# A two-layer graph network on one core: GpSimd's index columns at fixed places instead of copied in a loop

## The chip, the cores and the metric

The kernel runs on one core of one Trainium2 chip. The metric is the device time of one execution in microseconds (us), median of three runs. A core has five engines that run their own instruction streams and meet only at semaphores: TensorE (PE in the profile, its weight loads PEld), VectorE (DVE), ScalarE (ACT), GpSimd (POOL) and SyncE (SP), and 16 DMA engines that move data for them. The profile is one execution recorded by the hardware profiler.

## The reference, cut to what matters

Both layers gather node rows along 50000 edges, which are sorted by destination, compute something for each edge, and sum it by destination.

```python
edge_index = jnp.stack([src, dst])
# layer 0: mean of messages
m = jax.nn.relu(concat([x[src], x[dst]]) @ W_msg + b_msg)
agg = segment_sum(m, dst, n) / maximum(segment_sum(ones, dst, n), 1.0)[:, None]
h = concat([x, agg]) @ W_upd + b_upd          # then PReLU, batch norm over the nodes
x = layernorm(x + h)
# layer 1: attention with 4 heads, each node also with an edge to itself
x_l, x_r = elu(x @ w_in + b_in) @ w_l + b_l, elu(x @ w_in + b_in) @ w_r + b_r
z = leaky_relu(x_l[src] + x_r[dst] + edge_attr @ w_e, 0.2)
alpha = einsum('ehc,hc->eh', z, att)          # softmax over the edges of one destination
agg = segment_sum(x_l[src] * softmax(alpha), dst, n)
x = layernorm(x + elu(agg + bias_conv) @ w_out + b_out)
```

There are 50000 nodes and 50000 edges, all in float32, with 128 features.

## The kernel before, in words

Nodes and edges are worked on in groups of 512 (`G`), four tiles of 128 (`TILES`); there are 98 groups of either. Five stages follow one another: the first edge pass (L434 to L652, traced from about 117 to 1351 us), a pass over the nodes (to the batch norm's statistics), a second pass over the nodes (which writes `xl` and `xr`), the second edge pass (L968 to L1266, about 2260 to 3600 us), and a last pass over the nodes. Each stage has one program for each engine, built from small functions such as `gather(i, u)`, which do one step for group `g = 2 i + u` in the buffers of number `u` (two of each). `run_stages` (L65) writes an engine's program: at step s it calls, in a given order, every function with its lag, so `(scatter, 4)` works on group s - 4. The first steps and the last are written out; the steps between run in a loop of the engine (`Fori`) whose body holds four of them, with group numbers in registers.

In both edge passes GpSimd's program is, for each step, a `scatter` of an older group and then a `gather` of the newest. A transfer with indices (`indirect_dma_start`) takes its 128 row numbers from one column of a tile in SBUF. All row numbers lie in the tile `idx` (L236): for each group four columns of source rows, four of destination rows and four for the sums. As the group's number is a register in the loop, `gather` copies its eight columns to the small tile `gidx` (L495, second pass L1047) and `scatter` its four to `sidx` (L507, L1059), waits for that copy by a semaphore (`gidx_set`, `sidx_set`), and then starts four transfers (L499 and L514; L1051 and L1064). `gather_wide` (L114) reads a count from the tile `wide` and branches over a rare second gather; its line 122 shows no transfer in this trace. `need` (L56) is a wait; with `gate` given it also counts up a semaphore that nothing waits for.

What the first pass does with a gathered group, step by step: TensorE turns the gathered rows (`turn`, L531), picks the destination rows from a window (`pick_rows`, L542), multiplies (`messages` and `updates`, one group behind) and sums by destination (`sums`, L574 and L576, two groups behind, a chain over the four tiles with ScalarE's `hand_over`, L598). VectorE divides (`average`, L645 and L647); its fourth average of a group releases that group's scatter (`osum_ready`), four groups behind the newest gather. A gather into a buffer waits until TensorE has turned the group before in it. TensorE's order in a step is messages, sums 0, turn, sums 1, pick, sums 2, updates, sums 3 (L579).

In the second pass TensorE adds up `z` from gathered rows and picked rows (`turn`, L1091 and L1093, one group behind the gather), then come maxima, exponents and sums (L1133, L1135, three groups behind), ScalarE writes the results, and the scatter runs five groups behind (L1068).

Of the kernel before, what the change touches and what calls it, by code (L numbers as in the profile page):

```python
# [27 lines left out]
P = 128  # L28
D = 128
HEADS, C = 4, 32  # L30
TILES = 4
# [60 lines left out]


def inv_sqrt_steps(nc, y, v, t):


    newton = [lambda: nc.vector.scalar_tensor_tensor(t, y, -0.5, y, ALU.mult, ALU.mult),  # L97
              lambda: nc.vector.tensor_tensor(t, t, v, ALU.mult),  # L98
              lambda: nc.vector.scalar_tensor_tensor(y, t, 1.5, y, ALU.add, ALU.mult)]  # L99
    return [lambda: nc.vector.tensor_scalar(v, v, EPS, None, ALU.add),  # L100
            lambda: nc.vector.tensor_scalar(t.bitcast(I32), v.bitcast(I32), 1, None, ALU.logical_shift_right),  # L101
            lambda: nc.vector.tensor_scalar(y.bitcast(I32), t.bitcast(I32), -1.0, float(0x5F3759DF), ALU.mult, ALU.add),  # L102
            *newton, *newton, *newton]
# [9 lines left out]

def gather_wide(pool, gate, i, u, table, windows, rows, wide, loaded, wide_in, whole):  # L114


    count = pool.value_load(wide[0:1, bass.ds(i * 2 + u, 1)], min_val=0, max_val=16 * TILES * wide.shape[1])
    with pool.If(count):
        need(pool, loaded[u], (i + 1) * (16 * TILES), gate)
        for k in range(TILES):  # L120
            pool.indirect_dma_start(
                out=windows[u][:, k, 0, :], out_offset=None, in_=table,
                in_offset=bass.IndirectOffsetOnAxis(ap=rows[u][:, 1, k:k + 1], axis=0)).then_inc(wide_in, 16)
        pool.wait_ge(wide_in, count)
    pool.sem_inc(whole, 1)
# [45 lines left out]
def build(nc, x, src_col, dst_col, next_col, dst_row, next_row, prev_row, before_row, ea_row,  # L171
# [30 lines left out]
    with top:  # L202
# [231 lines left out]
        with ExitStack() as ctx:  # L434
            gidx = [sb(f"gidx{u}", [P, 2, TILES], I32, ctx) for u in range(2)]
            sidx = [sb(f"sidx{u}", [P, TILES], I32, ctx) for u in range(2)]
            xe = [sb(f"xe{u}", [P, TILES, D], F32, ctx) for u in range(2)]
# [15 lines left out]

            gidx_set, sidx_set, pos_in = sem("gidx_set"), sem("sidx_set"), sem2("pos_in")
            gathered, scattered, rows_in = sem2("gathered"), sem2("scattered"), sem2("rows_in")
# [31 lines left out]
            def _(pool):  # L487
                def hold(sem_, value):
                    need(pool, sem_, value, gate)

                def gather(i, u):
                    g = i * 2 + u
                    hold(gathered_t[0][u], i)
                    hold(gathered[u], i * (16 * TILES))
                    nc.gpsimd.tensor_copy(gidx[u][:, :, :], idx[:, bass.ds(g, 1), 0:2, :].rearrange("p o j k -> p (o j) k")  # L495
                                          ).then_inc(gidx_set, 1)
                    hold(gidx_set, g + 1)
                    for k in reversed(range(TILES)):
# [469 lines left out]
        with ExitStack() as ctx:  # L968
            gidx = [sb(f"gidxa{u}", [P, 2, TILES], I32, ctx) for u in range(2)]
            sidx = [sb(f"sidxa{u}", [P, TILES], I32, ctx) for u in range(2)]  # L970
            gl = [sb(f"gl{u}", [P, TILES, ROW3], F32, ctx) for u in range(2)]
# [25 lines left out]

            gidx_set, sidx_set, win_in, wide_in, whole = sem("a_gidx_set"), sem("a_sidx_set"), sem2("a_win_in"), sem("a_wide_in"), sem("a_whole")
            gathered, scattered, dst_in, mask_in = sem2("a_gathered"), sem2("a_scattered"), sem2("a_dst_in"), sem2("a_mask_in")
# [38 lines left out]
            def _(pool):  # L1038
                def hold(sem_, value):
                    need(pool, sem_, value, gate)  # L1040

                def gather(i, u):
# [3 lines left out]
                    hold(gathered[u], i * (16 * TILES))  # L1046
                    nc.gpsimd.tensor_copy(gidx[u][:, :, :], idx[:, bass.ds(g, 1), 0:2, :].rearrange("p o j k -> p (o j) k")  # L1047
                                          ).then_inc(gidx_set, 1)
                    hold(gidx_set, g + 1)
                    for k in range(TILES):  # L1050
                        pool.indirect_dma_start(  # L1051
                            out=gl[u][:, k, :], out_offset=None, in_=xl_t,
                            in_offset=bass.IndirectOffsetOnAxis(ap=gidx[u][:, 0, k:k + 1], axis=0)).then_inc(gathered[u], 16)
                    gather_wide(pool, gate, i, u, xr_t, xw, gidx, wide, win_in, wide_in, whole)

                def scatter(i, u):
                    g = i * 2 + u
                    hold(scattered[u], i * (16 * TILES))
                    nc.gpsimd.tensor_copy(sidx[u][:, :], idx[:, bass.ds(g, 1), 2, :].rearrange("p o k -> p (o k)")  # L1059
                                          ).then_inc(sidx_set, 1)  # L1060
                    hold(sidx_set, g + 1)
                    hold(osum_ready[u], i + 1)
                    for k in range(TILES):
                        pool.indirect_dma_start(  # L1064
                            out=sums1, out_offset=bass.IndirectOffsetOnAxis(ap=sidx[u][:, k:k + 1], axis=0),
                            in_=osum[u][:, k, :], in_offset=None, bounds_check=NP - 1, oob_is_err=False).then_inc(scattered[u], 16)

                run_stages(pool, [(scatter, 5), (gather, 0)], EG)  # L1068
                for u in range(2):
# [419 lines left out]
```

## Time and profile before

| | |
|---|---|
| median of three runs | 4268.21 us (4265.42 to 4272.99) |
| the profiled execution, span | 4273.5 us |
| mean granted clock of TensorE, share of 2.4 GHz | 0.794 |
| PE busy | 3418.7 us, 80% of the span |
| DVE busy | 2728.7 us, 64% |
| POOL busy | 2503.4 us, 59% |
| ACT busy | 1223.9 us, 29% |
| POOL, gathers of the first pass, L499 | 392 transfers, mean 977 ns |
| POOL, scatters of the first pass, L514 | 392 transfers, mean 1002 ns |
| POOL, gathers of the second pass, L1051 | 392 transfers, mean 1108 ns |
| POOL, scatters of the second pass, L1064 | 392 transfers, mean 1092 ns |

The profile's execution took a span of 4273.5 us from its first to its last instruction; it is one execution of its own, so its span may stand a few us to either side of the median. A row of the profile tells what an engine did, how long, and what ended the idle time before it; "issue" means that nothing in the trace was waited for. A transfer's row on POOL is the time in which GpSimd makes its descriptors, not that in which the data moves. An engine that is busy for most of a stretch need not be the one that sets its length: which wait ends last in that stretch decides it.

### The profile page before, as it was taken

How to read it: one execution, taken by the hardware profiler on the slowest of the kernel's cores; microseconds unless marked ns; L12 is line 12 of the kernel's file. 1: busy time of each engine (PE TensorE's matmuls, PEld its weight loads, DVE VectorE, ACT ScalarE, POOL GpSimd, SP SyncE). 2: the span in 40 equal slices, each digit the busy share in tenths (PEclk: the TensorE clock that was granted, in tenths of full speed). 3: DMA queues.
4: the chain of work that ended last, by engine and by line, in shares of the span. 5: the costliest groups of instructions: out<-in, count | busy, mean ns of one | idle time of the engine just before them, and what ended most of it. 6: DMA issues, size and time to landing. Idle time of an engine off the chain costs nothing. (4 is left out here: it accounts for less than half of the span.)

```text
span 4273.5 us, 86878 instructions
## 1 busy us (share of the span) xinstructions
PE 3418.7 (80%) x17350; PEld 2603.2 (61%) x17350; DVE 2728.7 (64%) x9778; ACT 1223.9 (29%) x3039; POOL 2503.4 (59%) x3341
## 2 busy tenths in 40 slices
PE   0788889888887996999998988898888886666665
PEld 0566666666665664777776666666666654565655
DVE  1334334343333667888885676666667665999999
ACT  0111111111112444666662111111211111333333
POOL 0566666666664222333335777777777776666665
PEclk9877777787777998999996676766666776777777
DMA  9544444454444895666664444444444443444444
GB/s 257 169 137 146 136 144 138 141 146 137 139 143 127 293 290 186 217 216 221 216 207 134 116 117 113 116 112 113 115 116 117 112 114 93 163 159 160 160 159 132
DMA packets 557287, 665.11 MB, mean 156 GB/s; under 512 B 69555, under 2 KB 325008, under 8 KB 557234
## 3 DMA queue, kind: packets, MB, share of 16 engines
q1 hardware_dynamic: 445842, 527.34, 40.0%
q0 software_dynamic: 58016, 111.44, 9.5%
q10 hardware_dynamic: 53376, 25.77, 2.2%
q14 instruction: 37, 0.30, 0.0%
q8 instruction: 16, 0.26, 0.0%
HBM read 445.97 MB, written 237.84 MB: 160 GB/s over the span
## 5 line engine op out<-in xcount | busy, mean ns | idle before, releaser
L1051 POOL DMA_INDIRECT gl<-xl,gidxa x392 | 434.2, 1108 | 185.2 <-issue 101.2
L1064 POOL DMA_INDIRECT sums<-osuma,sidxa x392 | 427.9, 1092 | 195.6 <-issue 188.4
L514 POOL DMA_INDIRECT sums<-osum,sidx x392 | 392.7, 1002 | 248.1 <-issue 175.7
L499 POOL DMA_INDIRECT xe<-in_x,gidx x392 | 383.0, 977 | 173.2 <-issue 89.3
L825 POOL TENSOR_SCALAR x<-r,ty 128x128 f32<-128x128 f32 x392 | 229.2, 597 | 379.6 <-DVE ty L166 379.6
L645 DVE RECIPROCAL rcnt<-ps_a 128x1 f32<-128x1 f32 x392 | 65.5, 167 | 460.9 <-ACT carry L598 459.4
L1093 PE MATMUL psa_z<-picka,xwa 128*128 128x128 f32 x1568 | 353.7, 370 | 0.0
L1347 PE MATMUL ps_o<-wout,el 128*128 128x128 f32 x784 | 153.8, 357 | 229.9 <-DVE el L1410 229.9
L1093 PEld LDWEIGHTS psa_z<-picka,xwa 128*128 128x128 f32 x1568 | 320.1, 284 | 0.0
L1133 PE MATMUL psa_a<-pay,samea 128*128 128x132 f32 x784 | 238.2, 397 | 90.0 <-ACT osuma L1162 90.0
L542 PE MATMUL ps_x<-pick,xw 128*128 128x128 f32 x1568 | 301.7, 371 | 1.6 <-DVE pick L623 1.6
L1133 PEld LDWEIGHTS psa_a<-pay,samea 128*128 128x128 f32 x784 | 161.0, 255 | 228.0 <-issue 224.3
L1091 PE MATMUL psa_z<-ident,gl 128*128 128x128 f32 x784 | 240.9, 403 | 69.1 <-DMA gl<-xl,gidxa 68.3
L1262 DVE COPY carrya<-psa_a 1x132 f32<-1x132 f32 x392 | 109.0, 278 | 292.5 <-PE psa_a L1135 287.1
L531 PE MATMUL ps_x<-ident,xe 128*128 128x128 f32 x392 | 82.9, 348 | 262.1 <-DMA xe<-in_x,gidx 261.8
L542 PEld LDWEIGHTS ps_x<-pick,xw 128*128 128x128 f32 x1568 | 277.7, 275 | 19.1 <-issue 14.0
L1347 PEld LDWEIGHTS ps_o<-wout,el 128*128 128x128 f32 x784 | 129.6, 250 | 251.1 <-DVE el L1410 251.1
L598 ACT ACTIVATE carry<-ps_a 1x129 f32<-1x129 f32 x392 | 105.5, 269 | 566.5 <-PE ps_a L576 562.7
L1332 POOL TENSOR_TENSOR a<-sn,ff 128x128 f32<-128x128 f32 x392 | 147.3, 405 | 205.5 <-DVE ff L1435 195.5
L1091 PEld LDWEIGHTS psa_z<-ident,gl 128*128 128x128 f32 x784 | 174.5, 275 | 140.2 <-issue 131.4
L1380 ACT ACTIVATE o<-r,ty 128x128 f32<-128x128 f32 x392 | 161.4, 482 | 340.4 <-DVE ty L166 340.4
L1135 PE MATMUL psa_a<-carrs,frowa 1*128 1x132 f32 x784 | 251.3, 410 | 0.6 <-DVE carrs L1254 0.5
(196 smaller groups left out, 8792.6 us busy)
## 6 DMA issues: line engine op xcount, KB each, us to landing
xw<-in_x SPq DMA_DIRECT2D x392, 128.0 KB
xn<-in_x SPq DMA_DIRECT2D x196, 256.0 KB, 3.0
x<-x SPq DMA_DIRECT2D x196, 256.0 KB, 3.0
xwa<-xr SPq DMA_DIRECT2D x392, 128.0 KB
sums<-blank SPq DMA_DIRECT2D x98, 272.0 KB
sn<-sums SPq DMA_DIRECT2D x98, 272.0 KB, 2.7
xl<-xlo SPq DMA_DIRECT2D x98, 264.0 KB, 3.0
ln<-xl SPq DMA_DIRECT2D x98, 264.0 KB, 2.9
```

What stands on the lines that cost most here:

```text
L499: pool.indirect_dma_start(out=xe[u][:, k, :], out_offset=None, in_=x, in_offset=bass.IndirectOffsetOnAxis(ap=gidx[u][:, 0, k:k + 1], axis= ...
L514: pool.indirect_dma_start(out=sums0, out_offset=bass.IndirectOffsetOnAxis(ap=sidx[u][:, k:k + 1], axis=0), in_=osum[u][:, k, :], in_offset ...
L542: last = nc.tensor.matmul(ps_x[1][:, k * P:(k + 1) * P], xw[u][:, k, w, :], pick[u][:, w, k * P:(k + 1) * P], start=w == 0, stop=w == HALV ...
L825: last = nc.gpsimd.tensor_scalar(x1[u][:, k, :], r[u][:, k, :], tiny[u][:, 0, k:k + 1], tiny[u][:, 1, k:k + 1], ALU.mult, ALU.add)
L1051: pool.indirect_dma_start(out=gl[u][:, k, :], out_offset=None, in_=xl_t, in_offset=bass.IndirectOffsetOnAxis(ap=gidx[u][:, 0, k:k + 1], ax ...
L1064: pool.indirect_dma_start(out=sums1, out_offset=bass.IndirectOffsetOnAxis(ap=sidx[u][:, k:k + 1], axis=0), in_=osum[u][:, k, :], in_offset ...
L1091: nc.tensor.matmul(ps_z[u][:, edges], gl[u][:, k, 0:D], ident[:, :], start=False, stop=False)
L1093: last = nc.tensor.matmul(ps_z[u][:, edges], xw[u][:, k, w, :], pick[u][:, w, edges], start=False, stop=k == TILES - 1 and w == HALVES - 1)
L1133: nc.tensor.matmul(ps_a[k][:, 0:ROW3], same[u][:, k, :], pay[u][:, k, :], start=True, stop=False)
L1135: nc.tensor.matmul(ps_a[k][:, 0:ROW3], frow[u][:, k * P:(k + 1) * P], carrs[:, :], start=False, stop=True).then_inc(agg_ps, 1)
L1347: last = nc.tensor.matmul(ps_o[u][:, k * D:(k + 1) * D], el[u][:, k * P:(k + 1) * P], wout[:, :], start=True, stop=True)
L1380: last = nc.scalar.activation(o[u][:, k, :], r[u][:, k, :], ACT.Identity, bias=tiny[u][:, 1, k:k + 1], scale=tiny[u][:, 0, k:k + 1])
```

## The change

`run_flat` takes the place of `run_stages` in GpSimd's programs of both edge passes. It calls the same functions in the same order, but for all 98 groups with numbers that are known when the program is written. The transfers take their columns from `idx`, `gather_wide` reads its count at a fixed place, and `gidx`, `sidx`, their copies, semaphores and waits are left out, as is `gate` in these programs. The other engines' programs stay as they are. The diff of the first pass; in the second the same lines change in the same way (`run_flat(pool, [(scatter, 5), (gather, 0)], EG)`).

```diff
+def run_flat(eng, stages, groups):
+    for s in range(groups + max(lag for _, lag in stages)):
+        for stage, lag in stages:
+            if 0 <= s - lag < groups:
+                stage((s - lag) // 2, (s - lag) % 2)
...
-def gather_wide(pool, gate, i, u, table, windows, rows, wide, loaded, wide_in, whole):
-    count = pool.value_load(wide[0:1, bass.ds(i * 2 + u, 1)], min_val=0, max_val=16 * TILES * wide.shape[1])
+def gather_wide(pool, i, u, table, windows, rows, wide, loaded, wide_in, whole):
+    count = pool.value_load(wide[0:1, i * 2 + u:i * 2 + u + 1], min_val=0, max_val=16 * TILES * wide.shape[1])
     with pool.If(count):
-        need(pool, loaded[u], (i + 1) * (16 * TILES), gate)
+        need(pool, loaded[u], (i + 1) * (16 * TILES))
         for k in range(TILES):
             pool.indirect_dma_start(
                 out=windows[u][:, k, 0, :], out_offset=None, in_=table,
-                in_offset=bass.IndirectOffsetOnAxis(ap=rows[u][:, 1, k:k + 1], axis=0)).then_inc(wide_in, 16)
+                in_offset=bass.IndirectOffsetOnAxis(ap=rows[:, i * 2 + u, 1, k:k + 1], axis=0)).then_inc(wide_in, 16)
...
                 def hold(sem_, value):
-                    need(pool, sem_, value, gate)
+                    need(pool, sem_, value)

                 def gather(i, u):
                     g = i * 2 + u
                     hold(gathered_t[0][u], i)
                     hold(gathered[u], i * (16 * TILES))
-                    nc.gpsimd.tensor_copy(gidx[u][:, :, :], idx[:, bass.ds(g, 1), 0:2, :].rearrange("p o j k -> p (o j) k")
-                                          ).then_inc(gidx_set, 1)
-                    hold(gidx_set, g + 1)
                     for k in reversed(range(TILES)):
                         pool.indirect_dma_start(
                             out=xe[u][:, k, :], out_offset=None, in_=x,
-                            in_offset=bass.IndirectOffsetOnAxis(ap=gidx[u][:, 0, k:k + 1], axis=0)).then_inc(gathered[u], 16)
-                    gather_wide(pool, gate, i, u, x, xw, gidx, wide, win_in, wide_in, whole)
+                            in_offset=bass.IndirectOffsetOnAxis(ap=idx[:, g, 0, k:k + 1], axis=0)).then_inc(gathered[u], 16)
+                    gather_wide(pool, i, u, x, xw, idx, wide, win_in, wide_in, whole)

                 def scatter(i, u):
                     g = i * 2 + u
                     hold(scattered[u], i * (16 * TILES))
-                    nc.gpsimd.tensor_copy(sidx[u][:, :], idx[:, bass.ds(g, 1), 2, :].rearrange("p o k -> p (o k)")
-                                          ).then_inc(sidx_set, 1)
-                    hold(sidx_set, g + 1)
                     hold(osum_ready[u], i + 1)
-                    if isinstance(i, int) and g == 0:
+                    if g == 0:
                         hold(cleared0, 16 * GROUPS)
                     for k in range(TILES):
                         pool.indirect_dma_start(
-                            out=sums0, out_offset=bass.IndirectOffsetOnAxis(ap=sidx[u][:, k:k + 1], axis=0),
+                            out=sums0, out_offset=bass.IndirectOffsetOnAxis(ap=idx[:, g, 2, k:k + 1], axis=0),
                             in_=osum[u][:, k, :], in_offset=None, bounds_check=NP - 1, oob_is_err=False).then_inc(scattered[u], 16)

-                run_stages(pool, [(scatter, 4), (gather, 0)], EG)
+                run_flat(pool, [(scatter, 4), (gather, 0)], EG)
```

## Rows read from the trace of the kernel before

**Rows 1.** The page's first line.
```profile
span 4273.5 us, 86878 instructions
```

**Rows 2.** Groups, POOL, 172.2 to 1323.3 us: count, busy, mean, idle before and releasers.
```profile
L514 POOL DMA_INDIRECT sums<-osum,sidx x368 | 369.0, 1003 | 220.5 <-issue 159.6 <-DVE osum L647 60.9
L499 POOL DMA_INDIRECT xe<-in_x,gidx x369 | 360.3, 976 | 162.9 <-issue 84.4 <-POOL gidx L495 78.4
```

**Rows 3.** The same view of the second pass, 2331.4 to 3556.0 us.
```profile
L1051 POOL DMA_INDIRECT gl<-xl,gidxa x365 | 406.9, 1115 | 173.2 <-issue 95.1 <-POOL gidxa L1047 78.1
L1064 POOL DMA_INDIRECT sums<-osuma,sidxa x364 | 398.1, 1094 | 180.2 <-issue 179.9 <-ACT gk L1147 0.3
```

**Rows 4.** Stretches: length, busy us of PE, PEld, DVE, ACT, POOL, clock, DMA, GB/s.
```profile
172.20:1323.30 1151.10, 985.44 (x4419) 746.71 (x4418) 449.96 (x1199) 214.29 (x552) 767.68 (x921) 0.78 0.48 141
2331.40:3556.00 1224.60, 1066.78 (x5044) 770.69 (x5044) 833.05 (x2477) 238.34 (x919) 869.31 (x911) 0.68 0.42 114
```

**Rows 5.** Timeline of POOL, one group: start, us, engine, instruction, idle before.
```profile
811.22 0.20 POOL L507 COPY sidx<-idx 128x4 int32 x1
812.45 1.01 POOL L514 DMA_INDIRECT sums<-osum,sidx  x1 [1.03 <-issue]
...
817.28 0.23 POOL L495 COPY gidx<-idx 128x8 int32 x1
818.36 1.01 POOL L499 DMA_INDIRECT xe<-in_x,gidx  x1 [0.85 <-POOL gidx L495]
...
822.22 0.94 POOL L499 DMA_INDIRECT xe<-in_x,gidx  x1 [0.31 <-issue]
823.15 0.20 POOL L507 COPY sidx<-idx 128x4 int32 x1
824.91 1.01 POOL L514 DMA_INDIRECT sums<-osum,sidx  x1 [1.55 <-DVE osum L647]
```

**Rows 6.** Waits of PE in either stretch: us in total, times, longest.
```profile
PE ps_x L531 <- DMA xe<-in_x,gidx: 160.9, 62, 5.0
...
PE psa_z L1091 <- DMA gl<-xl,gidxa: 66.6, 27, 4.2
```

**Rows 7.** Timeline of POOL in the second pass, two copies one written-out group apart.
```profile
2331.44 0.19 POOL L1059 COPY sidxa<-idx 128x4 int32<-128x4 int32 x1
...
2343.56 0.19 POOL L1059 COPY sidxa<-idx 128x4 int32<-128x4 int32 x1
```

**Rows 8.** Timeline of PE and DVE, first pass: turns and last averages.
```profile
751.01 0.66 PE L531 MATMUL ps_x<-ident,xe 128*128 128x128 f32 x4 [2.91 <-DMA xe<-in_x,gidx]
...
757.19 0.35 DVE L647 TENSOR_SCALAR osum<-ps_a,rcnt 128x128 f32<-128x128 f32 x1
...
801.95 1.11 PE L531 MATMUL ps_x<-ident,xe 128*128 128x128 f32 x4 [2.81 <-DMA xe<-in_x,gidx]
...
810.78 0.35 DVE L647 TENSOR_SCALAR osum<-ps_a,rcnt 128x128 f32<-128x128 f32 x1
...
823.62 0.35 DVE L647 TENSOR_SCALAR osum<-ps_a,rcnt 128x128 f32<-128x128 f32 x1
...
825.77 0.44 PE L531 MATMUL ps_x<-ident,xe 128*128 128x128 f32 x2
```

**Rows 9.** Short stretches, columns as in rows 4.
```profile
641.07:656.16 15.09, 15.09 (x49) 11.21 (x48) 4.84 (x13) 2.36 (x6) 9.52 (x13) 0.50 0.35 104
751.01:762.68 11.67, 8.38 (x49) 6.11 (x49) 5.10 (x13) 2.36 (x6) 8.00 (x10) 1.00 0.60 160
801.95:811.13 9.18, 9.18 (x43) 7.76 (x43) 2.25 (x8) 1.41 (x4) 6.80 (x8) 0.69 0.39 109
722.40:725.80 3.40, 0.38 (x3) 0.39 (x4) 1.41 (x4) 0.01 (x1) 2.00 (x4) 1.00 0.77 250
725.80:739.40 13.60, 13.60 (x45) 10.05 (x43) 3.80 (x10) 1.62 (x5) 9.22 (x12) 0.50 0.38 113
2592.21:2607.61 15.40, 14.62 (x56) 10.32 (x56) 7.82 (x26) 2.67 (x10) 10.99 (x13) 0.50 0.44 112
```

More of the change, by code:

```diff
@@ L434, in build @@
         with ExitStack() as ctx:
-            gidx = [sb(f"gidx{u}", [P, 2, TILES], I32, ctx) for u in range(2)]
-            sidx = [sb(f"sidx{u}", [P, TILES], I32, ctx) for u in range(2)]
             xe = [sb(f"xe{u}", [P, TILES, D], F32, ctx) for u in range(2)]
@@ L452, in build @@
             ps_a = [pb(f"ps_a{k}", ctx=ctx) for k in range(TILES)]
-            gidx_set, sidx_set, pos_in = sem("gidx_set"), sem("sidx_set"), sem2("pos_in")
+            pos_in = sem2("pos_in")
             gathered, scattered, rows_in = sem2("gathered"), sem2("scattered"), sem2("rows_in")
@@ L968, in build @@
         with ExitStack() as ctx:
-            gidx = [sb(f"gidxa{u}", [P, 2, TILES], I32, ctx) for u in range(2)]
-            sidx = [sb(f"sidxa{u}", [P, TILES], I32, ctx) for u in range(2)]
             gl = [sb(f"gl{u}", [P, TILES, ROW3], F32, ctx) for u in range(2)]
@@ L996, in build @@
             WE, WM, WC = 0, TILES * HEADS, 2 * TILES * HEADS
-            gidx_set, sidx_set, win_in, wide_in, whole = sem("a_gidx_set"), sem("a_sidx_set"), sem2("a_win_in"), sem("a_wide_in"), sem("a_whole")
+            win_in, wide_in, whole = sem2("a_win_in"), sem("a_wide_in"), sem("a_whole")
             gathered, scattered, dst_in, mask_in = sem2("a_gathered"), sem2("a_scattered"), sem2("a_dst_in"), sem2("a_mask_in")
@@ L1039, in hold @@
                 def hold(sem_, value):
-                    need(pool, sem_, value, gate)
+                    need(pool, sem_, value)
                 def gather(i, u):
@@ L1046, in gather @@
                     hold(gathered[u], i * (16 * TILES))
-                    nc.gpsimd.tensor_copy(gidx[u][:, :, :], idx[:, bass.ds(g, 1), 0:2, :].rearrange("p o j k -> p (o j) k")
-                                          ).then_inc(gidx_set, 1)
-                    hold(gidx_set, g + 1)
                     for k in range(TILES):
@@ L1052, in gather @@
                             out=gl[u][:, k, :], out_offset=None, in_=xl_t,
-                            in_offset=bass.IndirectOffsetOnAxis(ap=gidx[u][:, 0, k:k + 1], axis=0)).then_inc(gathered[u], 16)
-                    gather_wide(pool, gate, i, u, xr_t, xw, gidx, wide, win_in, wide_in, whole)
+                            in_offset=bass.IndirectOffsetOnAxis(ap=idx[:, g, 0, k:k + 1], axis=0)).then_inc(gathered[u], 16)
+                    gather_wide(pool, i, u, xr_t, xw, idx, wide, win_in, wide_in, whole)
                 def scatter(i, u):
@@ L1058, in scatter @@
                     hold(scattered[u], i * (16 * TILES))
-                    nc.gpsimd.tensor_copy(sidx[u][:, :], idx[:, bass.ds(g, 1), 2, :].rearrange("p o k -> p (o k)")
-                                          ).then_inc(sidx_set, 1)
-                    hold(sidx_set, g + 1)
                     hold(osum_ready[u], i + 1)
@@ L1064, in scatter @@
                         pool.indirect_dma_start(
-                            out=sums1, out_offset=bass.IndirectOffsetOnAxis(ap=sidx[u][:, k:k + 1], axis=0),
+                            out=sums1, out_offset=bass.IndirectOffsetOnAxis(ap=idx[:, g, 2, k:k + 1], axis=0),
                             in_=osum[u][:, k, :], in_offset=None, bounds_check=NP - 1, oob_is_err=False).then_inc(scattered[u], 16)
-                run_stages(pool, [(scatter, 5), (gather, 0)], EG)
+                run_flat(pool, [(scatter, 5), (gather, 0)], EG)
                 for u in range(2):
```

## The prediction

> **What bounds the kernel now.** I read, in this order, the span [rows 1], the table of GpSimd's instruction groups in each edge pass, the clock of both stretches, GpSimd's timeline of one group, the waits of TensorE, and last a table of short stretches with the granted clock. The two edge passes are the only stages that the change touches, so I cut a steady stretch out of each: 172.2 to 1323.3 us (92 groups in 1151.1 us, 12.51 us a group) and 2331.4 to 3556.0 us (91 groups in 1224.6 us, 13.46 us) [rows 2 to 4]; the counts are those of the scatters over four. Together they are 2376 of the span's 4273.5 us.
>
> In the first pass GpSimd never rests [rows 5]: copy of the scatter columns at 811.22, first scatter at 812.45, copy of the gather columns at 817.28, first gather at 818.36, last gather until 823.16, next copy at 823.15. That is 11.93 us for a group, and the mean of 12.51 is this chain plus the waits for the averages, 60.9 us in 32 of 92 groups [rows 2]. So GpSimd paces it. TensorE waits for the gathers, 160.9 us, though its mean granted clock there is only 0.78 [rows 4, 6]. The second pass looks the same from GpSimd: its waits for other engines there are next to nothing [rows 3], and TensorE waits 66.6 us for gathers [rows 6].
>
> **What the change removes from GpSimd's chain.** Ahead of the first gather stand 818.36 - 817.28 = 1.08 us, the copy and a wait for it; between two transfers with no copy between them there are 0.30 us (0.31 ahead of the last gather) [rows 5]. That saves 0.78 us. On the scatter's side it is 812.45 - 811.22 = 1.23 us, against 0.30: 0.93 us. GpSimd's floor falls by 1.71 us a group. From the groups' sums it is (369.0 + 360.3)/92 = 7.93 us of transfers and 8 x 0.30: **10.33 us** in the first pass, and (406.9 + 398.1)/91 = 8.85 + 2.40 = **11.25 us** in the second [rows 2, 3].
>
> **What it adds and moves.** Every group now has its own instructions. The waits are against constants, the index arithmetic and the counter `gate` vanish; all this is sequencer work, and it lies beside transfers: a copy starts in the very moment in which the last gather ends, although the load of `wide`, the branch and a wait stand between them [rows 5]. I cost it at nothing; the cover is the four transfers ahead, about 5 us, and if it is gone a released transfer starts 0.94 us late, as the scatter at 824.91 does after its average ended at 823.62 + 0.35 [rows 5, 8]. No step changes its order on GpSimd, and no other queue is touched; behind a scatter that waits for its average stand the same four gathers as before, and TensorE waits for those. Reading the index from `idx` instead of a small tile isn't in the trace; the nearest rows are the two kinds of transfer, 1003 and 976 ns [rows 2], so I take nothing and allow 8 x 0.027 = 0.2 us either way. Fetching straight-line code is not measured either, but the first groups of the second pass are already written out, and one of them took 2343.56 - 2331.44 = 12.12 us [rows 7] against 11.93 in a loop [rows 5]: I take nothing and allow 0.2 us either way.
>
> **What is late next, first pass.** The floor isn't reached, because GpSimd stands in a ring of two groups. A gather lands, TensorE turns it (801.95), the sums and averages of two groups earlier follow (until 810.78 + 0.35 = 811.13), that releases a scatter, then come four scatters and four gathers, and the last gather lands for the turn at 825.77 [rows 5, 8]. The pieces: turn to average p = 9.18 us there; release to start 0.94; first scatter to end of the last gather 823.16 - 812.45 = 10.71, after the change 0.78 less, 9.93; landing 825.77 - 823.16 = 2.61. p follows TensorE's clock: 9.18 at a granted 0.69, and 757.19 + 0.35 - 751.01 = 6.53 at 1.00 [rows 8, 9]. On the line between them the pass's mean clock of 0.78 [rows 4] gives 8.41. Before: (8.41 + 0.94 + 10.71 + 2.61)/2 = 11.34 us, less than GpSimd's own 11.93, so the copies are felt. After: (8.41 + 0.94 + 9.93 + 2.61)/2 = **10.95 us**, more than 10.33, so the ring takes over and 0.6 of the 1.71 us is lost to it, while the waits of 60.9 us are inside the ring's sum already. Saving (12.51 - 10.95) x 92 = **143 us**. Bounds: all at the upper clock the ring gives 10.0 and the floor of 10.33 holds (201 us); with p at 9.18 it is 11.34 (108 us).
>
> **Second pass.** There the rings are long (the sums run three groups behind), and TensorE itself is late. A group at the lower clock takes it 15.40 us, 14.62 of them busy [rows 9]; over the stretch it waits 66.6/91 = 0.73 us a group for gathers [rows 6]. With gathers always in time and nothing else altered it needs 13.46 - 0.73 = 12.73 us, which is above GpSimd's 11.25. I take 12.6, a little less, as fewer idle stretches should leave the upper clock a little more often (an estimate; no row prices it). Saving (13.46 - 12.6) x 91 = **78 us**. Bounds: 0, if the clock falls as far as the wait is worth, and 201 us at GpSimd's floor.
>
> **The clock** is the term that decides between bounds. In the first pass a wait for a gather is followed by the lower level: in 722.4 to 725.8 us TensorE was busy for 0.38 of 3.40 us, and in the next 13.6 us it was busy throughout at a granted 0.50, that is 1.2 GHz [rows 9]. Then a group costs 15.09 us against 8.38 us of work at the upper level [rows 9]. So earlier gathers may return more than the waits themselves. In the second pass a group at 0.50 has 14.62 of 15.40 us busy and keeps the lower level nevertheless [rows 9]. The Trainium skill, "TensorE: Matmul & The Clock Gate", part 1, has it that a busy TensorE is given 2.4 GHz and an idle one 1.2 GHz. By that rule alone the gathers' waits would be all that holds the clock down, and the first rival below would be the likeliest; the first pass agrees with it, the stretch of 14.62 us doesn't.
>
> **The rivals.** (1) *The clock rises and GpSimd's floors hold.* For it: the drop after an idle TensorE [rows 9]. Against it: TensorE low though busy, and that at the floor it would again idle 10.33 - 8.38 = 1.95 us a group. (12.51 - 10.33) x 92 + (13.46 - 11.25) x 91 = 402 us: 3866 us. (2) *The clock gives most of it back:* shorter waits, but more of them; p near 9.5, so 11.5 us in the first pass, and 13.2 in the second: 93 + 24 = 117 us, 4151 us. (3) *It doesn't do what it says:* the pauses of 0.85 and 1.03 us ahead of a first transfer belong to the waits on semaphores that stay, and only the copies themselves go, 0.23 + 0.20 us [rows 5]: 0.43 x 183 = 79 us, 4189 us. Against it: the wait that makes the pause is the one for the copy, and with transfers queued ahead nothing is left to be late. (4) *Slower: TensorE stays at the lower clock in the second pass.* Then a group there costs 15.40 us [rows 9], 1.94 x 91 = 177 us more; with 143 us won in the first pass the sum is 34 us, 4302 us. It decides from 13.46 + 143/91 = 15.03 us a group on. Against it: the mean clock there is 0.68 now [rows 4], with TensorE idle for longer than it will be.
>
> **How the numbers follow.** The profiled execution's span of 4273.5 us is 5.3 us above the median of the runs, 4268.2; the savings come off the median. 143 + 78 = 221, so **4047 us**. Chances: the forecast 0.55, with a range of its own from 3985 to 4105; rival 1 0.15; rival 2 0.14; rival 3 0.07; no change to speak of, for reasons that I don't see, 0.04; rival 4 0.05. From 3890 to 4160 lie the forecast, nearly all of rival 2 and some two thirds of rival 1, which need not reach both floors. About 0.2% is what a measurement can tell from no change here: faster 0.91, same 0.04, slower 0.05.
>
> **What would show it.** In the changed kernel's profile the four copies are gone, and pauses between transfers at the borders of a scatter or gather are 0.30 us unless another engine is named. In the first pass GpSimd's waits for the averages grow well above 60.9 us, at some 11 us a group; if they shrink, the ring was wrong, and rival 1 is on. TensorE's wait for gathers in the first pass falls below 160.9 us and the clock rises above 0.78. In the second pass TensorE's wait for gathers is nearly gone, and GpSimd waits for TensorE; a clock below 0.68 there would mean rival 2 or 4. A transfer of well over 1.0 us in the first pass, or pauses without a releaser every few groups, would mean that reading `idx` or fetching code costs what I put at nothing. The other stages must keep their times.

## The result, and the profile after

The changed kernel takes **4090.08 us** (median of 4 runs, 4078.05 to 4103.65), the kernel before, run beside it, 4270.60 us: a ratio of 0.958, 95% interval 0.956 to 0.961. That is 180 us saved, where 221 us were forecast, and 4047 us as the time. The profiled execution's span stands close to the median, as it did before [rows 1]:

```profile
span 4090.4 us, 84258 instructions
```

A steady stretch of each edge pass, columns as in [rows 4]. The first holds 84 groups from scatter to scatter, the second 90 (both counted by GpSimd's scatters), so a group takes 979.35/84 = 11.66 us instead of 12.51, and 1106.59/90 = 12.30 us instead of 13.46. With 92 and 91 groups, as the forecast has them, that is 78 + 106 us. From the first gather to the last scatter the first pass now takes 1158.1 us instead of 1237.1, the second 1216.3 instead of 1327.5. The stretch between them is 7 us longer, what follows is as long as before, and the span became 183 us shorter: the gain lies in the two passes and nowhere else. The granted clock rose from 0.78 to 0.83 and from 0.68 to 0.71:

```profile
240.22:1219.57 979.35, 839.24 (x4031) 635.28 (x4031) 409.59 (x1093) 195.86 (x504) 668.59 (x672) 0.83 0.52 151
2254.72:3361.31 1106.59, 1019.10 (x4971) 734.96 (x4971) 811.84 (x2439) 229.74 (x900) 761.70 (x720) 0.71 0.45 125
```

GpSimd's groups of instructions in the same stretches answer to [rows 2, 3]. There are no copies to wait for. In the first pass the waits for the averages grew from 51.4 us (28 groups of the same 84 in the kernel before) to 105.2 us (37 groups). In the second GpSimd, which waited for next to nothing, waits 90.8 us for TensorE and 54.9 us for ScalarE:

```profile
L514 POOL DMA_INDIRECT sums<-osum,idx x336 | 342.7, 1020 | 207.7 <-DVE osum L647 105.2 <-issue 102.5
L502 POOL DMA_INDIRECT xe<-in_x,idx x336 | 325.9, 970 | 102.4 <-issue 99.4 <-DVE osum L647 3.0
...
L1056 POOL DMA_INDIRECT sums<-osuma,idx x360 | 394.4, 1096 | 157.2 <-issue 102.4 <-ACT osuma L1154 54.9
L1046 POOL DMA_INDIRECT gl<-xl,idx x360 | 367.3, 1020 | 187.7 <-PE psa_z L1085 90.8 <-issue 85.2 <-ACT osuma L1154 11.6
```

GpSimd's timeline of one group of the first pass, against [rows 5]: the border from scatter to gather, which held a copy and 0.85 us, is now 0.30 us like any other (812.95 is the first gather), and so is the border to a scatter whose average is ready (818.01):

```profile
807.64 1.02 POOL L514 DMA_INDIRECT sums<-osum,idx  x1 [1.07 <-DVE osum L647]
...
811.66 0.98 POOL L514 DMA_INDIRECT sums<-osum,idx  x1 [0.30 <-issue]
812.95 0.99 POOL L502 DMA_INDIRECT xe<-in_x,idx  x1 [0.30 <-issue]
...
818.01 1.02 POOL L514 DMA_INDIRECT sums<-osum,idx  x1 [0.30 <-issue]
```

TensorE's longest waits (total, times, longest), the first pass and then the second, against [rows 6]. In the first the gathers are nearly as late as they were, 134.6 us against 149.2 in the same 84 groups of the kernel before. In the second no wait for a gather is left, and the largest is for ScalarE's factors:

```profile
PE ps_x L531 <- DMA xe<-in_x,idx: 134.6, 50, 5.3
...
PE psa_a L1125 <- ACT osuma L1154: 70.7, 81, 1.0
```

So the signs named ahead of the result are there: copies gone at 0.30 us, waits for averages up, TensorE's gather wait down a little in the first pass and gone in the second. What missed is the size of either pass: 78 us instead of 143, and 106 instead of 78.

**The ring, on the chip.** The forecast let the first pass go by a ring of two groups, with 8.41 + 0.94 + 9.93 + 2.61 us for two. Here are two neighbouring turns of the changed kernel, as in [rows 8]: TensorE's turn and VectorE's last average, GpSimd's first scatter and last gather, and the turn that this gather feeds; then turn, average and scatter of the group between.

```profile
738.07 1.03 PE L531 MATMUL ps_x<-ident,xe 128*128 128x128 f32 x4 [3.14 <-DMA xe<-in_x,idx]
...
747.39 0.35 DVE L647 TENSOR_SCALAR osum<-ps_a,rcnt 128x128 f32<-128x128 f32 x1
...
748.64 1.02 POOL L514 DMA_INDIRECT sums<-osum,idx  x1 [2.75 <-DVE osum L647]
...
757.81 0.95 POOL L502 DMA_INDIRECT xe<-in_x,idx  x1 [0.30 <-issue]
...
761.22 0.65 PE L531 MATMUL ps_x<-ident,xe 128*128 128x128 f32 x4 [3.50 <-DMA xe<-in_x,idx]
```

```profile
749.33 0.66 PE L531 MATMUL ps_x<-ident,xe 128*128 128x128 f32 x4
...
755.52 0.35 DVE L647 TENSOR_SCALAR osum<-ps_a,rcnt 128x128 f32<-128x128 f32 x1
...
759.07 1.02 POOL L514 DMA_INDIRECT sums<-osum,idx  x1 [0.30 <-issue]
```

The first turn: p = 747.74 - 738.07 = 9.67 us, start of the scatter 0.90, scatter to end of the last gather 10.12, landing 761.22 - 758.76 = 2.46; 23.15 us for two groups, 11.58 each, against 11.66 measured. The second has p = 755.87 - 749.33 = 6.54 us, and its scatter doesn't wait (0.30). The two rings of odd and even groups run side by side, and in these two turns it is the one with the long p that GpSimd waits for. The clock makes the difference. Short stretches, columns as in [rows 4], for these two p, and then for one group each of the second pass:

```profile
738.06:747.74 9.68, 9.67 (x42) 8.05 (x43) 2.25 (x8) 1.41 (x4) 6.00 (x7) 0.65 0.34 97
749.32:755.86 6.54, 6.54 (x43) 5.33 (x43) 3.36 (x11) 1.80 (x6) 5.02 (x6) 1.00 0.54 167
2635.70:2651.10 15.40, 14.62 (x57) 10.32 (x56) 8.89 (x28) 2.61 (x10) 7.85 (x8) 0.50 0.39 101
2466.29:2477.18 10.89, 9.93 (x56) 7.33 (x55) 9.02 (x28) 2.50 (x10) 8.45 (x8) 0.81 0.47 139
```

The forecast took p at the pass's mean clock. Its price at a given clock was right: 9.67 at 0.65 and 6.54 at 1.00 lie near the line through [rows 9], which has 9.52 and 6.53 there. But few groups stand near the mean: the 51 of 84 above a clock of 0.75 take 10.65 us, the 33 below it 13.21, and the ring closes through those. The second pass is split in the same way: at the lower level a group takes TensorE up to 15.40 us, and the group at 0.81 takes 10.89 us, which is GpSimd's chain there, (394.4 + 367.3)/90 + 8 x 0.30 = 10.86 us. Over the 90 groups, the 30 below a clock of 0.55 take 14.07 us and the others 11.41; 11 of the 30 take 15.40 us, in unbroken runs of four, two and five. In the kernel before the level made no such difference: 13.09 us below 0.55 and 13.63 above.

### The profile page after: what moved, and what is told of

It is laid out like the page before. It is cut to its first block and busy times, and to the rows that moved or that the text cites. A ratio compares the mean times of both kernels' runs of the same rounds, so it can differ in the third digit from the quotient of the medians.

```text
span 4090.4 us, 84258 instructions
## 1 busy us (share of the span) xinstructions
PE 3298.0 (81%) x17350; PEld 2508.7 (61%) x17350; DVE 2722.9 (67%) x9778; ACT 1219.2 (30%) x3039; POOL 2363.8 (58%) x2948
## 5 line engine op out<-in xcount | busy, mean ns | idle before, releaser
L514 POOL DMA_INDIRECT sums<-osum,idx x392 | 399.4, 1019 | 260.2 <-DVE osum L647 142.7
L1046 POOL DMA_INDIRECT gl<-xl,idx x392 | 400.0, 1020 | 228.2 <-PE psa_z L1085 106.9
L1056 POOL DMA_INDIRECT sums<-osuma,idx x392 | 429.1, 1095 | 176.0 <-issue 110.9
L502 POOL DMA_INDIRECT xe<-in_x,idx x392 | 380.4, 970 | 235.3 <-issue 231.3
L1085 PE MATMUL psa_z<-picka,xwa 128*128 128x128 f32 x1568 | 337.9, 357 | 0.0
L1085 PEld LDWEIGHTS psa_z<-picka,xwa 128*128 128x128 f32 x1568 | 303.5, 270 | 0.0
L542 PE MATMUL ps_x<-pick,xw 128*128 128x128 f32 x1568 | 280.4, 352 | 2.1 <-DVE pick L623 1.3
L542 PEld LDWEIGHTS ps_x<-pick,xw 128*128 128x128 f32 x1568 | 258.2, 258 | 18.5 <-issue 11.8
L1145 ACT ACTIVATE zba<-psa_z,cols 128x512 f32<-128x512 f32 x98 | 67.4, 687 | 644.5 <-PE psa_z L1085 644.5
L1083 PE MATMUL psa_z<-ident,gl 128*128 128x128 f32 x784 | 229.5, 386 | 0.6 <-DVE picka L1181 0.6
```

The costliest lines, as they stand in the source:

```text
L502: pool.indirect_dma_start(out=xe[u][:, k, :], out_offset=None, in_=x, in_offset=bass.IndirectOffsetOnAxis(ap=idx[:, g, 0, k:k + 1], axis=0 ...
L514: pool.indirect_dma_start(out=sums0, out_offset=bass.IndirectOffsetOnAxis(ap=idx[:, g, 2, k:k + 1], axis=0), in_=osum[u][:, k, :], in_offs ...
L542: last = nc.tensor.matmul(ps_x[1][:, k * P:(k + 1) * P], xw[u][:, k, w, :], pick[u][:, w, k * P:(k + 1) * P], start=w == 0, stop=w == HALV ...
L1046: pool.indirect_dma_start(out=gl[u][:, k, :], out_offset=None, in_=xl_t, in_offset=bass.IndirectOffsetOnAxis(ap=idx[:, g, 0, k:k + 1], axi ...
L1056: pool.indirect_dma_start(out=sums1, out_offset=bass.IndirectOffsetOnAxis(ap=idx[:, g, 2, k:k + 1], axis=0), in_=osum[u][:, k, :], in_offs ...
L1083: nc.tensor.matmul(ps_z[u][:, edges], gl[u][:, k, 0:D], ident[:, :], start=False, stop=False)
```

## The experiments

The numbers per group and the clocks below are those of the same stretches as above, 84 and 90 groups, cut at the first transfer of a scatter. In the changed kernel they are 11.66 us (0.83) and 12.30 us (0.71); in the kernel before, cut at the same groups, 12.48 (0.78) and 13.46 (0.68).

### Which part of the edit makes the gain

**Written out, copies kept.** Only `run_stages` becomes `run_flat`.

```diff
-                run_stages(pool, [(scatter, 4), (gather, 0)], EG)
+                run_flat(pool, [(scatter, 4), (gather, 0)], EG)
```

> The kernel before with GpSimd's programs of both edge passes written out for all groups, but the columns still copied and waited for. My theory: only the copy and its wait were in GpSimd's chain, the loop's own work was hidden; groups stay at 12.5 and 13.4 us, total 4270 us (4255 to 4285). Rival: the written-out program itself (no loop, constants in the waits) brought the gain; then about 4090 us.

Measured: 4275.42 us, ratio 0.999 (0.996 to 1.001); 12.48 and 13.47 us a group. Writing the program out is worth nothing by itself. The copy ahead of a gather costs what it did in the loop, 0.22 + 0.88 us (GpSimd's timeline, first pass):

```profile
815.94 0.22 POOL L503 COPY gidx<-idx 128x8 int32<-128x8 int32 x1
817.04 1.01 POOL L507 DMA_INDIRECT xe<-in_x,gidx  x1 [0.88 <-POOL gidx L503]
```

**Loops and copies kept, the copies a step ahead.** Both copies stand between the scatters and the gathers of the step before, so that no transfer stands right behind the wait for its own copy.

```diff
-                run_stages(pool, [(scatter, 4), (gather, 0)], EG)
+                run_stages(pool, [(scatter, 5), (columns_out, 4), (columns_in, 0), (gather, 1)], EG)
```

> The kernel before, loops kept, but the columns of a gather and a scatter are copied one step earlier, between the four scatters and the four gathers, so that no transfer waits for a copy. My theory: what counts is the wait; the two copies of 0.2 us stay on GpSimd and lengthen the first pass's ring of two groups by 0.4 us, so 11.9 us a group there and 12.3 in the second pass, 4112 us (4095 to 4135). Rival (the written-out program brought the gain): 4270 us, or a little less.

Measured: 4132.78 us, ratio 0.969 (0.955 to 0.982); 11.88 (0.82) and 12.71 us (0.68). The numbers per group are from the longer of its two executions, 4157 us. So the pause behind the copies is the larger part of the gain, and it could be had in a loop. About 43 us are left between this and the changed kernel (with so wide an interval that is rough), though the borders, 0.49 and 0.30 us where nothing else is waited for, are only some 0.2 us a group longer. This kernel keeps the counters, too; what those cost comes next.

**No copies, but the counter kept.** In the kernel before, each wait of these programs counts up `gate` when it is through. The forecast put the disappearance of this counter at nothing.

```diff
                 def hold(sem_, value):
-                    need(pool, sem_, value)
+                    need(pool, sem_, value, gate)
```

> The changed kernel with no copies, but with the counter on `gate` put back behind each wait of GpSimd's programs in both passes. With transfers queued ahead these instructions run beside them: pauses between transfers stay at 0.30 us, and the time within 10 us of the changed kernel's 4090 us. If a counter costs what the pause behind a copy's wait cost, 0.6 us ahead of each first transfer, GpSimd's chain is 1.2 us a group longer, 4150 to 4200 us.

Measured: 4140.08 us (4121.33 to 4180.39), ratio 0.967 (0.962 to 0.971), which just doesn't touch the changed kernel's interval: of the 180 us, 50 by the medians and 36 by the ratios belong to the counter. Neither expectation holds. The pauses between transfers stay at 0.30 us, as the first said, and still the time rose. It rose where GpSimd waits. TensorE's last picks of a group and the gather that they release, in the changed kernel and then in this one:

```profile
2581.56 0.63 PE L1085 MATMUL psa_z<-picka,xwa 128*128 128x128 f32 x2
...
2582.47 0.99 POOL L1046 DMA_INDIRECT gl<-xl,idx  x1 [2.29 <-PE psa_z L1085]
```

```profile
2592.00 0.64 PE L1085 MATMUL psa_z<-picka,xwa 128*128 128x128 f32 x2
...
2593.69 1.35 POOL L1046 DMA_INDIRECT gl<-xl,idx  x1 [4.21 <-issue]
```

From 2582.19 to 2582.47 are 0.28 us, from 2592.64 to 2593.69 are 1.05 us. Wherever GpSimd stood idle for over 1.2 us ahead of such a gather it is the same: 0.27 to 0.28 us in all 34 cases of the changed kernel, 1.00 to 1.07 us in all 48 of this one. With nothing queued ahead the counters stand bare. There are three of them, as `gather` has two more waits behind the one for TensorE in the second pass; together they cost 0.77 us. In 45 of the 48 cases the profile no longer names TensorE as the releaser, but "issue". The first pass takes 11.79 us (0.81), where the scatter behind an average starts 0.92 us late, hardly later than the 0.90 without the counter; the second takes 13.02 us (0.65). There are more groups at the lower clock there: 43 of 90 are below 0.55, against 30. These two lengths are those of the profiled execution, at 4180 us the longest of the four and 40 us above their median, so they show where the time goes and overstate how much.

### Where in the first pass a copy costs

**The gather's copy put back**, in both passes.

```diff
+                    nc.gpsimd.tensor_copy(gidx[u][:, :, :], idx[:, g, 0:2, :]).then_inc(gidx_set, 1)
+                    hold(gidx_set, g + 1)
```

The transfers then read `gidx` again (not shown).

> The changed kernel with only the gather's copy of its index columns and the wait for it put back, in both passes (0.78 us a group of GpSimd's time). If the first pass goes by the ring of two groups, the copy stands inside it: 0.78/2 = 0.39 us a group, with 92 groups 36 us; in the second pass GpSimd now waits for TensorE and hides it: near 4126 us. If GpSimd's chain were still the limit in both passes: 0.78 x 183 = 143 us, near 4233 us.

Measured: 4139.47 us, ratio 0.970 (0.966 to 0.974); 11.83 (0.83) and 12.74 us (0.67). The total is near the first theory's 4126 us, and yet the run doesn't speak for it, as the edit put back much less than was meant: the pause behind the copy is 0.27 us, not 0.85. The border costs 0.48 us instead of 0.30. For 0.18 us the two theories stand 0.09 us a group apart in the first pass, too little to be told by its 0.17.

```profile
807.11 0.22 POOL L503 COPY gidx<-idx 128x8 int32<-128x8 int32 x1
807.60 1.01 POOL L506 DMA_INDIRECT xe<-in_x,gidx  x1 [0.27 <-POOL gidx L503]
```

**The same with the counter behind the copy's wait**, as the kernel before has it:

```diff
-                    hold(gidx_set, g + 1)
+                    need(pool, gidx_set, g + 1, gate)
```

> As e6_after_gather_copy, where the pause from the last scatter to the first gather came out at 0.48 us instead of the 1.05 of the kernel before, now with the counter on `gate` behind the wait for the copy, as the kernel before has it. If the dear part of a copy is the instruction that stands between its wait and the transfer, the pause is 1.05 us again, 0.75 above the changed kernel's 0.30. In the first pass it then stands inside the ring: above the 11.89 us a group of e7_after_scatter_copy, which put back the same time outside the ring, 11.95 to 12.1 us; in the second 12.5 to 12.9 us: near 4165 us. If ring and place don't matter, the first pass has e7's 11.89 us; if GpSimd's chain were the limit throughout, 12.4 us, and 4230 us.

Measured: 4195.92 us (4171.84 to 4217.51), ratio 0.983 (0.978 to 0.989); 12.11 (0.82) and 12.79 us (0.69), about as the expectation has it, in the shortest of the four executions; the median is 31 us above the 4165. One counter brings the pause back whole:

```profile
805.55 0.21 POOL L503 COPY gidx<-idx 128x8 int32<-128x8 int32 x1
806.62 1.01 POOL L506 DMA_INDIRECT xe<-in_x,gidx  x1 [0.86 <-POOL gidx L503]
```

**The scatter's copy put back**, ahead of the wait for the average. Two waits stand behind this copy, its own and that for the average, and where the average is ready the pause is 0.85 us without any counter (the first two lines below). Whether it is the second wait that makes it isn't shown: in the changed kernel a scatter starts 0.90 us behind its average though that wait is its last and no counter follows, while a gather starts 0.28 us behind TensorE with two more waits between.

```diff
+                    nc.gpsimd.tensor_copy(sidx[u][:, :], idx[:, g, 2, :]).then_inc(sidx_set, 1)
+                    hold(sidx_set, g + 1)
                     hold(osum_ready[u], i + 1)
```

> The changed kernel with only the scatter's copy of its index columns and the wait for it put back, in both passes (0.93 us a group of GpSimd's time). It stands ahead of the wait for the average, so by the ring theory it costs nothing where GpSimd waits for that average, which is in about half the groups, and at most 0.93 us in the others: 0 to 43 us in the first pass, nothing in the second, 4090 to 4133 us. If GpSimd's chain were still the limit in both passes: 0.93 x 183 = 170 us, near 4260 us.

```profile
811.85 0.19 POOL L512 COPY sidx<-idx 128x4 int32<-128x4 int32 x1
812.88 1.43 POOL L518 DMA_INDIRECT sums<-osum,sidx  x1 [0.85 <-POOL sidx L512]
...
823.25 0.19 POOL L512 COPY sidx<-idx 128x4 int32<-128x4 int32 x1
825.46 1.01 POOL L518 DMA_INDIRECT sums<-osum,sidx  x1 [2.02 <-DVE osum L651]
```

Measured: 4144.40 us, ratio 0.971 (0.966 to 0.977); 11.89 (0.82) and 12.58 us (0.69). In the first pass this is +0.23 us a group, inside the 0 to 0.47 that the ring allowed, and half of the 0.45 that the same 0.75 us cost inside the ring (12.11 us), each from one profiled execution. The lines show why: where the scatter waits for its average anyway (825.46), the copy lies under that wait. Sorted by the granted clock, the 51 groups above 0.75 take 11.36 us instead of the 10.65 of the changed kernel, and the 33 below it take 12.71 instead of 13.21. For the second pass the expectation of no cost was wrong, in this run and in the one with the gather's copy alone: GpSimd's waits for TensorE there lie in the groups at the lower clock, and don't hide what GpSimd does in the others.

### The ring cut open

Four buffers for the averages instead of two, which VectorE fills in turn (its program is adapted, not shown), and the scatter five groups behind. The gathers of a group then stand behind an average that is one group older, and the ring closes over three groups.

```diff
-            osum = [sb(f"osum{u}", [P, TILES, D], F32, ctx) for u in range(2)]
+            osum = [sb(f"osum{u}", [P, TILES, D], F32, ctx) for u in range(4)]
...
-                run_flat(pool, [(scatter, 4), (gather, 0)], EG)
+                run_flat(pool, [(scatter, 5), (gather, 0)], EG)
```

> The changed kernel, but in the first pass four buffers for the averaged sums instead of two, and GpSimd scatters five groups behind instead of four. A group's last gather then no longer stands behind the average of two groups earlier: the ring turn, average, scatter, gather, turn closes over three groups instead of two. If this ring sets the first pass of the changed kernel (11.66 us a group), 23.28 us over three groups is 7.8 us, so GpSimd's own chain of 10.3 to 10.6 us holds: with 98 groups some 100 to 130 us less, near 3980 us, and the clock of the first pass rises above 0.83. If TensorE at its mixed clock sets it, little is gained: 11.4 to 11.7 us a group, 4065 to 4095 us. The second pass keeps its 12.3 us a group either way.

Measured: 4001.35 us (3980.72 to 4029.04), ratio 0.937 (0.932 to 0.943); 10.49 (0.90) and 12.32 us (0.70). The ring is shown to be what held the first pass: GpSimd waits for no average any more, and its chain alone, (348.2 + 327.8)/84 + 2.40 = 10.45 us, is the length of a group (the stretch, columns as in [rows 4], then GpSimd's groups, first pass):

```profile
234.54:1115.34 880.80, 776.56 (x4024) 585.61 (x4023) 408.78 (x1090) 193.99 (x503) 675.99 (x672) 0.90 0.58 167
```

```profile
L533 POOL DMA_INDIRECT sums<-osum,idx x336 | 348.2, 1036 | 102.4 <-issue 95.4 <-DMA xe<-in_x,idx 4.0 <-DVE osum L666 3.0
L521 POOL DMA_INDIRECT xe<-in_x,idx x336 | 327.8, 976 | 102.4 <-issue 98.7 <-DVE osum L666 3.7
```

The clock rose with it, without any other edit, and groups at a low clock cost no more than others: 10.4 us below 0.75, 10.5 above. The edit also frees VectorE from waiting for the scatter of two groups earlier, but no such wait shows in the changed kernel's first pass.

### The clock

**Unused matmuls in the kernel before.** TensorE multiplies values that nobody reads, three times ahead of the wait for a gather in the first pass and twice at two places of a step in the second. The waits for the tiles that these matmuls write stand ahead of them (not shown).

```diff
+                    for _ in range(3):
+                        nc.tensor.matmul(ps_x[0][:, 0:256], ident[:, :], dstf[:, 0:256], start=True, stop=True)
                     pe.wait_ge(gathered[u], (i + 1) * (16 * TILES))
```

> The same added matmuls in the kernel before. My theory: GpSimd's chain of 11.95 us in the first pass and about 13.4 in the second paced it, so a high clock brings little: the waits for averages of the first pass go, 0.5 us a group, about 4220 us (4195 to 4265), and the distance to the changed kernel with the same matmuls is GpSimd's 1.7 us and more in each of 196 groups, some 330 us. Rival: TensorE's clock paced the kernel before as well; then the time falls to some 4100 us or less.

Measured: 4264.84 us, ratio 0.998 (0.996 to 1.001); 12.33 (0.90) and 13.46 us (0.82). The gain of some 50 us that was expected of this run didn't come, and that is the best evidence for the first step of the prediction: a clock that rises from 0.78 to 0.90 and from 0.68 to 0.82 moves the kernel before by nothing that can be measured, as GpSimd sets its pace (columns as in [rows 4], 84 and 90 groups):

```profile
247.48:1283.10 1035.62, 913.09 (x4536) 683.97 (x4536) 411.07 (x1091) 194.34 (x504) 707.03 (x840) 0.90 0.50 142
2325.80:3537.09 1211.29, 1112.73 (x5676) 792.70 (x5675) 816.13 (x2438) 233.58 (x900) 864.74 (x900) 0.82 0.43 114
```

**The same in the changed kernel.**

> The changed kernel with matmuls whose results are not used on TensorE: three of 256 columns ahead of its wait for a gather in the first pass, two at the same place and two ahead of the sums in the second. They fill idle time, so that the clock can stay at 2.4 GHz. My theory: the clock is what keeps the groups above GpSimd's floors of 10.33 and 11.25 us; with a clock near 1.0 the passes come to about 10.5 and 11.5 us a group, 3890 us (3860 to 3940). Rival: the ring and TensorE's order are too long at either clock; the clock rises but the time stays at 4090 us or grows by the added matmuls (about 1.7 and 2.2 us a group at 2.4 GHz).

Measured: 3895.25 us, ratio 0.913 (0.910 to 0.916). With the clock at its upper level in both passes (columns as in [rows 4]), a group takes 894.04/84 = 10.64 and 1011.41/90 = 11.24 us:

```profile
231.80:1125.84 894.04, 824.65 (x4540) 609.01 (x4540) 413.26 (x1094) 194.36 (x505) 673.97 (x672) 1.00 0.58 165
2152.74:3164.15 1011.41, 941.22 (x5717) 664.68 (x5715) 809.32 (x2450) 240.36 (x909) 792.01 (x720) 1.00 0.51 137
```

So once the copies are gone, a high clock is enough to bring both passes to GpSimd's floors, and the same matmuls that moved the kernel before by some 5 us, less than can be measured, are worth 195. The Trainium skill, "TensorE: Matmul & The Clock Gate", part 1, has a busy TensorE at 2.4 GHz and an idle one at 1.2; this run agrees with it, while the group of 14.62 us busy in 15.40 at 0.50, above, doesn't.

**One matmul fewer at each place.**

> As e3_after_busy_pe, with fewer of the added matmuls that serve no purpose but to keep TensorE at work: two instead of three ahead of the wait for a gather in the first pass, one instead of two at either place in the second. If the upper clock needs only that no wait stands bare, the time stays near 3895 us with a clock of 0.99 in both passes; if the amount of work matters, the clock falls back toward 0.83 and 0.71 and the time lies between 3920 and 4090 us.

Measured: 4005.09 us, ratio 0.937 (0.933 to 0.940); 11.61 (0.87) and 11.38 us (0.88). With these the clock doesn't hold, as the second expectation had it. In the first pass the ring is back at its old length; in the second most of the gain stays. The first pass:

```profile
241.31:1216.79 975.48, 898.61 (x4373) 673.13 (x4372) 413.33 (x1094) 194.90 (x505) 669.86 (x672) 0.87 0.53 152
```

**Both remedies**, four buffers and the unused matmuls, and then the matmuls in the second pass alone.

> e5_after_four_sums (four buffers in the first pass) and the added matmuls of e3_after_busy_pe, which serve no purpose but to keep TensorE at work, together. If GpSimd's transfers and their pauses are the limit of both passes once neither the ring nor the clock is: 10.45 us a group in the first pass and 11.2 in the second, that is 0.15 x 98 less than e3 measured (3895), near 3880 us. If the four buffers gave their gain by another way than the ring, the two gains add: 3895 - 90 = near 3805 us.

> As e9_four_sums_busy, with the added matmuls in the second pass alone. With four buffers GpSimd sets the first pass at either clock (10.49 us a group at 0.90 in e5), so the clock there is worth nothing any more: within 10 us of e9_four_sums_busy, near 3885 us. If the lower clock still cost something in the first pass, it is above e9 by more than 15 us.

Measured: 3869.93 us, ratio 0.905 (0.902 to 0.907), and 3880.21 us, ratio 0.907 (0.904 to 0.910). The gains don't add; both runs sit on GpSimd's floors. Their first passes take 883.86/84 = 10.52 us at a clock of 1.00, and 881.01/84 = 10.49 us at 0.88:

```profile
233.10:1116.96 883.86, 822.37 (x4545) 606.60 (x4543) 414.93 (x1096) 194.31 (x505) 678.94 (x672) 1.00 0.59 168
```

```profile
234.56:1115.57 881.01, 787.41 (x4033) 593.09 (x4032) 410.36 (x1093) 195.11 (x504) 676.18 (x673) 0.88 0.58 168
```

With the ring open the clock is worth nothing in the first pass, and it isn't the mean clock that opens it: at 0.87 with the ring closed, a few lines above, a group took 11.61 us, at 0.88 with the ring open 10.49. The two are the fastest kernels of this study, 220 and 210 us below the changed one, and their intervals overlap.

## Why the prediction was right and where it was off

**GpSimd paced the kernel before:** right. Raising TensorE's clock there changed nothing (4264.84 us).

**The copies cost 0.78 and 0.93 us a group:** right in size, since all borders came out at 0.30 us. What in them was dear was not looked into. On the gather's side it is neither the copy nor its wait, but the counter that stands between that wait and the transfer: the pause is 0.27 us with the wait alone and 0.86 with the counter behind it. On the scatter's side the pause of 0.85 us came back without a counter, and what makes it stays open. The rival by which these pauses belonged to the waits that stay is out, as the pauses went.

**The first pass goes by a ring of two groups, 10.95 us:** the mechanism is shown (the four buffers took it away, 10.49 us; 0.75 us inside the ring cost about twice what they cost outside), but the term p was mis-sized. It was taken at the mean clock, 8.41 us. Over the 53 of 94 steps in which the scatter directly followed its average, the pieces are 9.12 + 0.90 + 10.29 + 3.04 = 23.35 us (means over these steps, paired as in the ring above), 11.68 a group. p is 0.71 too low in the forecast, transfers and landing 0.36 and 0.43 (the landing is 2.74 us in the 45 steps in which TensorE stood waiting for it; in the others its own work came first); half of the sum is the missing 0.7 us. The bound given for p = 9.18, 11.34 us (its terms give 11.33), was too narrow as well: p reaches 11.02 us in one of these steps, at a clock of 0.51.

**Transfers from `idx` and code fetched straight cost nothing:** right. The transfers take 1020 and 970 ns against 1003 and 976, and a written-out program with copies takes 4275.42 us. It is this run that shows it; the forecast's own row for it set a group of the second pass [rows 7] against one of the first.

**The counter costs nothing under its cover:** wrong, some 35 to 50 us. Its cover was named, the transfers ahead, and a price for the case without it, but not that the change itself takes the cover away: where GpSimd comes to wait for TensorE, the counter stands bare.

**The second pass, 12.6 us:** 12.30 measured, 106 us instead of 78, and the picture behind it was only half right. TensorE's waits for gathers went, as forecast; the sum without them was 12.73 us. But the mean of TensorE's need is no limit. At the lower clock a group takes it up to 15.40 us, above it GpSimd's chain of 10.9 us holds, and the pass is a mixture, whose shares shift. The kernel with four buffers, whose second pass is the same, agrees (12.32 us); every bit of GpSimd time put back gave between 12.58 and 13.02. How a later gather, for which TensorE doesn't visibly wait, lowers the clock there is not settled: the list of waits shows no link. So 12.6 came near by a mean that isn't the mechanism.

**The total** owes something to luck. The forecast gave the first pass 65 us too much and the second 28 too little. Had the second pass saved its 78 us and no more, the same first pass would have given 4268.2 - 78 - 78 = 4112 us, above the forecast's own range.

**The rivals.** That the clock returns the rest and GpSimd's floors hold, 3866 us, is what the unused matmuls made of it: 10.64 and 11.24 us against floors of 10.33 and 11.25, and 3895 us. The changed kernel alone gets no further than clocks of 0.83 and 0.71. That the clock gives most of it back (11.5 and 13.2 us) was nearer than the forecast in the first pass, with 11.66, and far off in the second. That TensorE stays at the lower clock throughout the second pass is refuted: 0.71.

## What to carry to other kernels

A mean clock hides two kinds of groups. Price a chain at the level at which it closes: a ring between engines goes by its slow turns, and what is saved in the fast ones is lost in waiting. Where an engine issues transfers behind a wait, look at what stands between the two: ahead of a gather one counter cost 0.6 us and three cost 0.8, ahead of a scatter behind an average next to nothing. And when a bound has moved, try its remedies again, since the same unused matmuls gave nothing that can be measured before the change and 195 us behind it.

## What had not been expected of the hardware

A counter between GpSimd's wait and a gather costs far more than its place in a program suggests: 0.27 us from a copy to the transfer with the wait alone, 0.86 with one counter behind it, and 0.28 us behind a wait for TensorE, 1.05 with three counters behind it. It isn't so for every transfer: a scatter starts 0.90 us behind its average without a counter and 0.92 with one. Where transfers are queued ahead a counter costs nothing that a row shows. And the counters alone lowered the granted clock: over a whole execution it is 0.79 to 0.81 in the four runs with them and 0.82 in the four without.
